# A second wait for GpSimd's gathers: half of a round's batch is released behind the next round's first block

**Profiler page.** One profiled execution on the slowest core, in us unless ns is written; L12 is line 12 of the kernel. 1 busy time (PEld: TensorE's weight loads), 2 busy tenths in 40 slices (PEclk: granted clock), 3 DMA queues, 4 the chain that ended last, 5 costly groups with the idle time before them and its releaser, 6 DMA issues.

```text
span 723.0 us, 25778 instructions
## 1 busy us (share of the span) xinstructions
PE 557.4 (77%) x7686; PEld 521.0 (72%) x7687; DVE 475.3 (66%) x1043; ACT 400.3 (55%) x2013; POOL 425.4 (59%) x422
## 2 busy tenths in 40 slices
PE   3485797889887879877887879898888777876663
PEld 3465697779786868777876868787787776866553
DVE  6975667666666767676767676667767654775443
ACT  0112766575756576576656666667576737443302
POOL 8777677775736766677577646676757774400000
PEclk9576988886888798799888878777888968786665
DMA  2324465656655665665655655565656644433102
GB/s 55 56 34 71 88 117 121 118 120 111 126 99 119 116 123 111 124 113 109 122 110 123 112 112 110 119 116 120 116 120 113 125 76 104 87 75 61 42 1 60
DMA packets 331507, 71.47 MB, mean 99 GB/s; under 512 B 274321, under 2 KB 325199, under 8 KB 331472
## 3 DMA queue, kind: packets, MB, share of 16 engines
q1 hardware_dynamic: 267312, 51.79, 35.2%
q0 software_dynamic: 12544, 12.87, 9.5%
q10 hardware_dynamic: 51616, 6.41, 5.7%
HBM read 45.37 MB, written 25.60 MB: 98 GB/s over the span
## 4 chain that ended last, share of the span: by engine, by line
issue 29%; SPq 26%; DVE 18%; DVEq 12%; PE 7%; POOL 6%; ACT 1%; ACTq 1%; DMA 0%; POOLq 0%
SPq L347 14%; SPq L349 12%; POOL feat L465 5%; DVE z L824 4%; DVE x_t L983 4%; DVE z_window L939 4%; DVEq L241 3%; PE ps_y L571 3%; DVEq L824 2%; DVE yout L993 2%; PE ps_z L498 1%; DVEq L816 1%; DVEq L234 1%; PE ps_y L608 1%; DVE rstd L988 1%
## 5 line engine op out<-in xcount | busy, mean ns | idle before, releaser
L465 POOL DMA_INDIRECT feat<-in_x,src_idx x392 | 416.7, 1063 | 199.8 <-issue 118.9
L571 PE MATMUL ps_y<-z_window,onehot 128*128 128x64 bf16 x5292 | 219.8, 211 | 20.0 <-DVE z_window L939 19.3
L571 PEld LDWEIGHTS ps_y<-z_window,onehot 128*128 128x128 bf16 x5292 | 215.3, 111 | 27.5 <-DVE z_window L939 25.7
L685 ACT ACTIVATE square<-ps_y 128x64 bf16<-128x64 f32 x784 | 161.9, 237 | 109.8 <-PE ps_y L562 108.3
L498 PE MATMUL ps_z<-wz,feat_t 97*128 97x64 f32 x784 | 135.9, 346 | 48.3 <-DVE z_rest L816 48.3
L498 PEld LDWEIGHTS ps_z<-wz,feat_t 97*128 97x128 f32 x784 | 129.5, 258 | 55.9 <-DVE z_rest L816 51.6
L685 ACT ACTIVATION_READ_ACCUMULATOR square<-ps_y 128x1 f32 x784 | 159.4, 223 | 0.0
L944 DVE TENSOR_TENSOR onehot<-node_of_col,dst_in_group 128x2304 bf16<-128x2304 bf16 x98 | 131.3, 1339 | 19.4 <-issue 19.1
L993 DVE TENSOR_TENSOR yout<-y_sb,rstd 128x512 f32<-128x512 f32 x100 | 64.8, 689 | 109.4 <-issue 108.8
L562 PE MATMUL ps_y<-wx,x_t 128*128 128x128 f32 x784 | 128.8, 314 | 6.2 <-issue 6.2
L562 PEld LDWEIGHTS ps_y<-wx,x_t 128*128 128x128 f32 x784 | 111.7, 220 | 7.3 <-issue 7.2
(11 more groups left out here) (146 smaller groups left out, 177.6 us busy)
## 6 DMA issues: line engine op xcount, KB each, us to landing
xin<-in_x SPq DMA_DIRECT2D x388, 48.0 KB
out<-yout SPq DMA_DIRECT2D x97, 192.0 KB
xin<-in_x SPq DMA_DIRECT2D x396, 16.0 KB
out<-yout SPq DMA_DIRECT2D x99, 64.0 KB
feat<-in_x,src_idx POOLq DMA_INDIRECT x392
feat<-in_edge_attr ACTq DMA_DIRECT2D x97, 64.0 KB
z<-in_src SPq DMA_DIRECT2D x1, 192.0 KB
z<-in_dst SPq DMA_DIRECT2D x1, 192.0 KB
```

Of the source, the lines that this page charges most:

```text
L465: nc.gpsimd.indirect_dma_start(out=feat[h][:, feat_at(k) + c, 0:C], out_offset=None, in_=x[:, :], in_offset=bass.IndirectOffsetOnAxis(ap=s ...
L571: nc.tensor.matmul(ps_y[h][:, col:col + C], onehot[h][:, slot, a, :], z_window[h][:, slot, part * C:(part + 1) * C], start=False, stop=Fal ...
L685: sq = nc.scalar.activation(square[:, q, :], ps_y[h][:, q * C:(q + 1) * C], ACT.Square, accum_out=sumsq[:, h, q:q + 1])
```

**Starting point.**

| what | before |
|---|---|
| time, median of 3 runs | 725.15 us (724.43 to 725.5) |
| the profiled execution's own time, and its span | 724.78 us, 723.0 us |
| busy: TensorE, VectorE, GpSimd, ScalarE | 77%, 66%, 59%, 55% |
| granted TensorE clock, mean | 0.788 of full speed |
| gathers, L465 | 392, 416.7 us busy, from 10.0 to 625.0 us (starts) |
| GpSimd's waits for `round_done` | 79.7 us in 23 waits |
| TensorE's L490 waits for gathers to land | 49.0 us in 24 waits |
| TensorE's L498 waits for z_rest of VectorE | 48.3 us in 33 waits |
| from one round to the next (VectorE's first scaling L993 at 303.57 and at 315.92 us) | 12.35 us |

**Task.**

```python
msg = jnp.concatenate([x[src], edge_attr], axis=1) @ W1 + b1      # 50000 x 128
agg = jax.ops.segment_sum(msg, dst, num_segments=100000)
y   = x + jnp.concatenate([x, agg], axis=1) @ W2 + b2             # 100000 x 64
out = (y - mean(y)) / sqrt(var(y) + 1e-5)                         # over the 64 features
```

**Change tried.** The gathers of the first half of round k wait for `round_done` as before. Those of the second half wait for a new semaphore as well, `round_half`, which TensorE raises once per round: behind the first block of the round's first unit, or, if the round has no unit, after its messages. The second half of round k thereby starts when TensorE has issued the first block of round k - 1. TensorE's loop over the units is written out for it, with two more branches.

```diff
+        round_half = sem("first_block_issued_by_pe")
...
                     pool.wait_ge(round_done, k - LAG - 3)
+                if h == 1 and k >= LAG + 4:
+                    pool.wait_ge(round_half, k - LAG - 2)
                 for c in range(CB):
...
             with pe.Fori(LAG + 2, PAIRS - 1) as k:
                 edge_round(k)
-                for_units(pe, mybir.EngineType.PE, k - LAG, unit)
+                done, now = read_units(mybir.EngineType.PE, k - LAG)
+                with pe.If(now <= done):
+                    pe.sem_inc(round_half)
+
+                def unit_and_half(u):
+                    block_sum(u, 0)
+                    with pe.If(u <= at):
+                        pe.sem_inc(round_half)
+                    block_sum(u, 1)
+
+                with pe.If(now > done):
+                    first_unit = pe.alloc_register(None)
+                    pe.reg_alu(first_unit, done, 0, ALU.max)
+                    at = pe.snap(first_unit, min_val=0, max_val=PAIRS - 1)
+                    with pe.Fori(at, now) as u:
+                        unit_and_half(u)
                 pe.sem_inc(round_done)
```

**After the run.** Run time went up by 6.6%.

| what | before | after |
|---|---|---|
| time, median | 725.94 us | 773.76 us |
| ratio to before, 95% interval | | 1.0657, 1.0635 to 1.0678 |
| span of the profiled execution | 723.0 us | 769.3 us |
| granted TensorE clock, mean | 0.788 | 0.746 |
| start of the second half's gathers, round 6 | 81.79 us | 83.12 us |

A forecast was written before the change was run, and what follows sets the result against it. The prediction took a VectorE and SyncE loop, 12.35 us a round, as the bound; the new wait's loop of 13.35 us adds 1.0 us in 36 rounds, plus 36 us, giving 760 us, range 733 to 790.

The forecast's parts named there:

- The kernel before was bound elsewhere, and a late second half was hidden there: A VectorE and SyncE loop sets the round, 12.35 us; TensorE's 3.13 us gather wait is hidden by z's rest.
- The length of the loop: From one round's first block to the next: 14.2 us at TensorE's longer times, 12.5 at shorter, 13.35 between.
- The round before and the count of rounds: Loop 1.0 us over the present 12.35 us round; 36 of 43 waiting rounds counted, giving plus 36 us.
- The clock: TensorE's messages and window sums take either 2.56 and 2.73 us or 1.91 and 1.75; the loop is put between.
- The added branches are small: On TensorE, the branches added by the change cost little; no size given.
- The strongest other side: TensorE stays at shorter times, loop stays hidden, gathers lose long ones (1.43 us against 0.94): about 719 us; faster given 8%.
- The tail is untouched: The time behind the last gather does not change; no size given.

**Why the prediction was right.**

The main cause is a loop that the new wait closes: the first block of a round releases four gathers, these land, TensorE transposes them, makes the messages and sums the next round's first block, which releases the next four. It took 14.00 us a round in the changed kernel, where a round took 12.82 before, over 42 rounds: 49.7 us by the starts of the second half's gathers, 45.7 by TensorE's first transposes. TensorE's lower clock lengthens this loop: in 16 of the 42 turns the granted clock was 0.50 from the transposes to the dense products, and these took 14.9 us on average; in none was it 1.00 there. With the same instructions but the release one round earlier the kernel took 724.85 us, as before (725.7); with two gathers behind the wait in place of four, 725.54; with the second block added to the loop, 958.5.

- **The kernel before was bound elsewhere, and a late second half was hidden there.** Said of the loop of SyncE's loads and VectorE, with TensorE waiting for gathers in time that it would have waited anyway for z_rest, the remainder of z from VectorE. Right: TensorE's wait for z_rest was 48.3 us before and 4.1 after, its wait for gathers rose from 49.0 to 114.6, and SyncE's share of the chain that ended last fell from 26% to 2%.
- **The length of the loop.** Forecast by parts between 12.5 us (TensorE at its shorter times) and 14.2 (longer times), 13.35 in the middle. Two turns in a row in the trace took 12.52 and 15.32 us: four gathers 4.94 and 5.85, landing 1.60 and 1.82, from the transposes to the release 5.2 and 6.9, and 0.74 from the release to the first gather in both. The mean of 14.00 lies near the upper figure. Four terms were off, and they partly offset each other. A half batch was taken as 5.65 us and took 5.10 on average. The path on TensorE was counted to the end of the dense products, but the semaphore rises just before they start. The longer times, 2.56 us for the messages and 2.73 for the sums, were not yet those at the clock of 0.50 throughout, which are 3.51 and 3.09. And 0.74 us from release to gather was missing.
- **The round before and the count of rounds.** The forecast compared with 12.35 us, one round's time in the middle, while the mean of the rounds with the wait was 12.82; it counted 36 rounds, and all 42 intervals together gave 49.7 us. So 1.0 x 36 = 36 us stood for 1.18 x 42 = 49.7. That the difference of 1.0 comes close to 1.18 is luck in part: the loop was taken 0.65 us too short and the round before it 0.47 too short. The direction and the mechanism held, the size was about a quarter short in these rounds.
- **The clock.** The forecast took it as a choice between two sets of times and put the middle. It is a feedback: TensorE waits for gathers, the granted clock behind the wait is lower, and the work that is slowed is itself in the loop. The mean clock of these rounds fell from 0.81 to 0.75. With six transposes put into the wait whose result nobody uses it rose to 0.83 and the kernel took 754.48 us: about 19 of the 48 us came back with the clock. The rest is not separated. In that kernel the 8 turns with the clock at 1.00 from the transposes to the dense products took 11.6 us on average, less than a round before, and the 14 turns at 0.50 to 0.53 took 14.7, so the clock may stand behind more than those 19 us. The Trainium skill, in "TensorE: Matmul & The Clock Gate", section "Part 1: The HAM clock gate", says that the throttled clock is the default and that activity releases it; the trace agrees, with 1.00 ahead of a wait of 3.73 us and 0.50 behind it.
- **The added branches are small.** Right: with all of them in place and the release one round earlier the ratio to before was 0.999 (0.9976 to 1.0005).
- **The strongest other side**, that TensorE keeps its shorter times, so that the loop stays under a round, and gathers lose their long ones, did not come. Its condition on TensorE failed: no turn of the changed kernel had the clock at 1.00 from the transposes to the dense products, and where six unused transposes brought it there, a turn did stay under a round, with 11.6 us. The mean gather went from 1063 to 1058 ns, so that parting the batch took nothing from the overlap with VectorE.
- **The tail is untouched.** Nearly right. From the start of the last second half to the end it took 98.0 us in place of 102.7, but the new wait moves that start: GpSimd waits 4.73 us for it in the last round. From TensorE's first transposes of the last round it took 93.9 us in place of 94.6.

**What to carry to other kernels.**

When a wait is added so that an engine's own progress releases its own later input, add up the whole loop (release, issue of all that stands behind it, landing, and the consumer's work to the next release) and compare it with what a round takes now: here 14.0 us against 12.8 cost 48 us, while the same stop with two gathers fewer behind it cost nothing. Take TensorE's part of such a loop at its times at the lower clock, because the loop makes it wait: here a turn took 14.7 to 14.9 us at 0.50 and 11.6 at 1.00, and the round that it had to beat lay between. And where a consumer waits for one input without loss, as TensorE did here for gathers (49.0 us), look for another input that comes as late (z_rest, 48.3 us): that second wait is the slack to spend.
